# Linear attention of a decoder kernel: the keys' sums from a column of ones beside the values

## The chip, the cores and the metric

The kernel runs on the 8 cores of one Trainium2 chip, as two dies of four cores (0 to 3 and 4 to 7). The cores don't talk to each other. Each computes the whole of the early stages for its own order of the rows, and its own 64 of the 512 positions in the late ones. The metric is the device time in microseconds of the slowest core.

## What is computed

A decoder of two layers in post-norm form: every sub-layer adds its result to x and normalises. The change lies in the first of six sub-layers, linear attention over 4 sequences of 512 positions with 512 features in 16 heads of 32, all in f32:

```python
Q = relu(x @ Wq.T + bq);  K = relu(x @ Wk.T + bk);  V = x @ Wv.T + bv
Q, K = Q * decay, K * decay                 # decay = exp(-pos / n)
KV   = einsum('bhnd,bhne->bhde', K, V)      # 32 x 32 per head
Ksum = K.sum(axis=n)                        # 32 per head
Z    = 1 / (einsum('bhnd,bhd->bhn', Q, Ksum) + 1e-6)
out  = einsum('bhnd,bhde->bhne', Q, KV) * Z
x    = layernorm(x + out @ Wo.T + bo)
```

Behind it come softmax cross-attention, a ternary feed-forward, gated delta attention, retention and a gene feed-forward. None of their code is touched.

## The kernel before

`decoder` calls six stages one after the other. Each opens a block in which the five engines run their own instruction lists, and loads are issued by the stage that needs them; cross-attention's first loads (L408) are issued when the block of linear attention has ended. The eight banks of PSUM (128 partitions x 512 f32) are shared by all stages. Order between engines comes from semaphores, counted by the class `Steps`: every engine has a list of step names in program order, `step(name)` adds one to the engine's semaphore, and `now(b, name)` is the value that it has once that step of batch b is done.

`linear_attention` (L80) runs over the four sequences ("batches", B). D = 512 features are KT = 4 blocks of P = 128, and 512 positions are TPB = 4 tiles of 128. In one batch:

- TensorE makes the queries (L147), transposed: features on partitions, one bank per block of features. ScalarE adds the bias and applies relu (L242 and L252), GpSimd multiplies by the decay (L281) into q_t.
- TensorE makes the keys (L171, banks 4 to 7), with positions on partitions. VectorE adds the bias (L296), ScalarE applies relu and decay (L257) into k_tok.
- TensorE makes the values (L181, banks 0 to 3). VectorE adds the bias (L300) into v_tok, [128, 4 tiles, 512].
- Then come the products over the positions. For each block j of 128 features, four matmuls accumulate k_tok's block against v_tok's block into bank 4, columns j * 128 on (L191); the step is `kv`. Sixteen more with the same stationary blocks take a 128 x 128 square of ones as the moving operand, into bank 5 (L196, step `ksum`): each of their 128 columns holds the keys' sums.
- VectorE copies both banks out (L307), kv first, and multiplies by a mask of the heads (squares[:, C_HEADS]), for a block of 128 features holds four heads and only the diagonal 32 x 32 pieces count.
- `ratio(j)` (L200) multiplies kv and ksum with q_t: numerator (L203) and denominator (L204), in two banks. TensorE waits for VectorE's `ksum` first, then for GpSimd's `q_decay`. ScalarE adds 1e-6 (L262), VectorE takes the reciprocal (L312) and multiplies (L314) into out_t. Behind the first two ratios TensorE makes the first queries of the next batch.
- TensorE applies Wo (L221) into banks 4 to 7; VectorE adds x and bias (L319), takes the statistics (L322, L324) and normalises into x_tok (L327, L329). GpSimd has prepared x plus bias (L285).

SP loads the first x_t and all weights at the start, then the x_t of batches 1 to 3 (L137), each after the last values of the batch that used the buffer before (`v3` of two batches back). GpSimd's first work waits for the whole of x_tok to have landed. The engine lists are written out by hand; no planner orders them.

Of the kernel before, what the change touches and what calls it, by code (L numbers as in the profile page):

```python
# [22 lines left out]
ALU = mybir.AluOpType  # L23
# [3 lines left out]
P = 128  # L27
CORES = 8
B, SEQ, D = 4, 512, 512
OWN = SEQ // CORES  # L30
OWN_TILES = B * OWN // P
KT = D // P
TPB = SEQ // P
# [37 lines left out]
def each(name, n):  # L71
    return [f"{name}{i}" for i in range(n)]
# [7 lines left out]
def linear_attention(nc, A, x_tok, squares, columns, psum):  # L80
# [7 lines left out]
    with ExitStack() as ctx:  # L88
        def sb(name, shape, dt=F32):
            return ctx.enter_context(nc.sbuf_tensor("la_" + name, shape, dt))  # L90
# [3 lines left out]
        b_k, b_v, b_o = (sb(n, [P, D]) for n in ("b_k", "b_v", "b_o"))  # L94
        decay_row, decay_col = sb("decay_row", [P, SEQ]), sb("decay_col", [P, TPB])
        x_t = [sb(f"x_t{d}", [P, KT, SEQ]) for d in range(2)]
        q_t, q_relu = sb("q_t", [P, KT, SEQ]), sb("q_relu", [P, KT, SEQ])
        k_lin, k_tok, v_tok = (sb(n, [P, TPB, D]) for n in ("k_lin", "k_tok", "v_tok"))
        kv, ksum = sb("kv", [P, KT, P]), sb("ksum", [P, KT, P])
        z_t, out_t = sb("z_t", [P, KT, SEQ]), sb("out_t", [P, KT, SEQ])  # L100
        x_bias, y = sb("x_bias", [P, TPB, D]), sb("y", [P, TPB, D])
# [3 lines left out]
        def sem(name):  # L105
            return ctx.enter_context(nc.semaphore("la_" + name))
# [3 lines left out]
        w_q_in, w_k_in, w_v_in, w_o_in, b_q_in = (sem(n) for n in ("w_q_in", "w_k_in", "w_v_in", "w_o_in", "b_q_in"))  # L110

        pe_first, act_first = Steps(sem("pe_first"), ["q0"]), Steps(sem("act_first"), ["q_relu0"])
        pe_did = Steps(sem("pe_did"), each("q", KT)[1:] + each("k", TPB) + each("v", TPB) + ["kv", "ksum"]
                       + each("ratio", KT) + each("y", TPB))
        act_did = Steps(sem("act_did"), each("q_relu", KT)[1:] + each("k_relu", TPB) + each("z_eps", KT) + each("std", TPB))
        pool_did = Steps(sem("pool_did"), each("q_decay", KT) + each("x_bias", TPB))
        dve_did = Steps(sem("dve_did"), each("k_lin", TPB) + each("v_lin", TPB) + ["kv", "ksum"]
                        + [s + str(j) for j in range(KT) for s in ("z", "out")]
                        + [s + str(j) for j in range(TPB) for s in ("res", "stats", "moments")]
                        + [s + str(j) for j in range(TPB) for s in ("rstd", "norm")])  # L120
# [20 lines left out]
        def _(pe):  # L141
# [16 lines left out]
            for b in range(0, B):  # L158
# [7 lines left out]
                for j in range(TPB):  # L166
# [3 lines left out]
                    for c in range(KT):  # L170
                        mm = pe.matmul(psum[4 + j][:, :], x_t[b % 2][:, c, j * P:(j + 1) * P], w_k[:, c, :],  # L171
                                       start=c == 0, stop=c == KT - 1)
# [13 lines left out]
                pe.wait_ge(squares_in, 16)  # L186
                pe.wait_ge(*act_did.now(b, f"k_relu{TPB - 1}"))
                pe.wait_ge(*dve_did.now(b, f"v_lin{TPB - 1}"))
                for j in range(KT):
                    for c in range(TPB):  # L190
                        mm = pe.matmul(psum[4][:, j * P:(j + 1) * P], k_tok[:, c, j * P:(j + 1) * P],  # L191
                                       v_tok[:, c, j * P:(j + 1) * P], start=c == 0, stop=c == TPB - 1)
                mm.then_inc(*pe_did.step("kv"))
                for j in range(KT):
                    for c in range(TPB):
                        mm = pe.matmul(psum[5][:, j * P:(j + 1) * P], k_tok[:, c, j * P:(j + 1) * P],  # L196
                                       squares[:, C_ONES, :], start=c == 0, stop=c == TPB - 1)
                mm.then_inc(*pe_did.step("ksum"))

                def ratio(j):  # L200

# [2 lines left out]
                    pe.matmul(psum[j % 2 * 2 + 1][:, :], ksum[:, j, :], q_t[:, j, :], start=True, stop=True) \  # L204
                        .then_inc(*pe_did.step(f"ratio{j}"))

                pe.wait_ge(*dve_did.now(b, "ksum"))
                for j in range(2):
                    ratio(j)
                if b + 1 < B:  # L210
# [59 lines left out]

        @block.gpsimd
        def _(pool):
            pool.sem_inc(*pool_did.start())
            pool.wait_ge(rows_in, 96)
            pool.wait_ge(tokens_in, 16)
            for b in range(0, B):
                for j in range(KT):
                    pool.wait_ge(*(act_did.now(b, f"q_relu{j}") if j else act_first.now(b, "q_relu0")))

                    pool.wait_ge(*pe_did.before(b, f"ratio{j}"))  # L280
                    pool.tensor_tensor(q_t[:, j, :], q_relu[:, j, :], decay_row[:, :], ALU.mult) \  # L281
                        .then_inc(*pool_did.step(f"q_decay{j}"))
                for j in range(TPB):
                    pool.wait_ge(*dve_did.before(b, f"res{j}"))
                    pool.tensor_tensor(x_bias[:, j, :].unsqueeze(1), x_tok[:, bass.ds(b * TPB + j, 1), :],  # L285
                                       b_o[:, :].unsqueeze(1), ALU.add).then_inc(*pool_did.step(f"x_bias{j}"))

        @block.vector
        def _(dve):
            dve.sem_inc(*dve_did.start())  # L290
            dve.wait_ge(rows_in, 96)
            for b in range(0, B):
# [4 lines left out]
                        .then_inc(*dve_did.step(f"k_lin{j}"))  # L297
                for j in range(TPB):
                    dve.wait_ge(*pe_did.now(b, f"v{j}"))
                    dve.tensor_tensor(v_tok[:, j, :], psum[j][:, :], b_v[:, :], ALU.add) \  # L300
                        .then_inc(*dve_did.step(f"v_lin{j}"))


                dve.wait_ge(squares_in, 16)
                for name, dst, bank in (("kv", kv, 4), ("ksum", ksum, 5)):
                    dve.wait_ge(*pe_did.now(b, name))
                    dve.tensor_tensor(dst[:, :, :], psum[bank][:, :].rearrange("p (j e) -> p j e", e=P),  # L307
                                      squares[:, C_HEADS, :].unsqueeze(1).to_broadcast([P, KT, P]), ALU.mult) \
                        .then_inc(*dve_did.step(name))
                for j in range(KT):  # L310
                    dve.wait_ge(*act_did.now(b, f"z_eps{j}"))
                    dve.reciprocal(z_t[:, j, :], z_t[:, j, :]).then_inc(*dve_did.step(f"z{j}"))  # L312
# [2521 lines left out]
```

## Time and profile before

| what | us |
|---|---|
| median of the three runs shown | 2655.57 |
| the three runs | 2807.63, 2655.57, 2617.6 |
| the profiled execution's own time | 2630.26 |
| its span, core 6, the slowest | 2628.7 |
| fastest core's span in it | 2599.0 |
| TensorE matmul busy, core 6 | 2210.2 (84%) |
| VectorE, ScalarE, GpSimd busy | 1404.9, 1175.1, 705.5 |

The span runs from a core's first instruction to its last; the execution's own time includes what lies around it. Durations and starts in the rows are those of core 6 in the profiled execution. PE is TensorE's matmuls, PEld its weight loads, DVE VectorE, ACT ScalarE, POOL GpSimd, SPq the queue of SyncE. Every f32 matmul leaves two records, so 64 matmuls are x128. Matmuls are pipelined: the mean ns of one record is longer than the distance between the starts of two.

### The profile page before, as it was taken

What the parts mean: (1) busy time and instruction counts of PE and PEld (TensorE: products, weight loads), DVE (VectorE), ACT (ScalarE), POOL (GpSimd) and SP (SyncE); (2) the same over time, 40 slices, a digit from 0 to 9 for tenths busy, and PEclk for the clock granted to TensorE, in tenths of its full rate; (3) what the DMA queues carried; (4) which work ended last, traced back from release to release, by engine and by line L of the source; (5) the groups of instructions that cost most, each with busy time, mean ns of one, the idle gap of its engine ahead of it and who ended that gap; (6) DMA issues with size and microseconds to landing.
All of it is one profiled execution on the core that took longest, in us unless ns stands there. A gap on an engine that the chain in (4) does not pass through costs nothing. (4 is left out here: it accounts for less than half of the span.)

```text
span 2628.7 us, 45595 instructions; the slowest of 8 cores (2599.0 to 2628.7 us)
## 1 busy us (share of the span) xinstructions
PE 2210.2 (84%) x13754; PEld 1411.0 (54%) x13762; DVE 1404.9 (53%) x2872; ACT 1175.1 (45%) x2610; POOL 705.5 (27%) x1306
## 2 busy tenths in 40 slices
PE   7999799874666587989899999999999999988784
PEld 3444344432333264666566666666666666666462
DVE  0444455775677533555555555555555555552325
ACT  1111156664666524454545555555545555552111
POOL 1111011111666402233324242424242424241000
PEclk9999877987788778899999999999999999986787
DMA  6000041100000010111111111111111111112610
GB/s 199 1 17 0 16 160 33 31 23 16 1 1 1 1 51 19 44 44 29 45 44 44 28 44 45 44 29 44 45 44 28 44 44 36 38 25 87 184 45 8
DMA packets 169579, 110.49 MB, mean 42 GB/s; under 512 B 74368, under 2 KB 150272, under 8 KB 166016
## 3 DMA queue, kind: packets, MB, share of 16 engines
q1 hardware_dynamic: 167616, 97.87, 13.4%
q10 hardware_dynamic: 1728, 9.71, 1.2%
q8 instruction: 120, 1.97, 0.3%
q14 instruction: 115, 0.94, 0.1%
HBM read 87.10 MB, written 19.92 MB: 41 GB/s over the span
## 5 line engine op out<-in xcount | busy, mean ns | idle before, releaser
L1387 PE MATMUL bank<-da_x_t,da_weights 128*128 128x512 f32 x1024 | 538.1, 623 | 12.2 <-DVE da_conv_q L2029 9.6
L1888 POOL TENSOR_TENSOR da_outer_product<-da_blocks_in,da_blocks_inv 64x15 f32<-64x15 f32 (+7 forms) x480 | 137.1, 286 | 785.1 <-DMA da_blocks_in<-da_grams 719.7
L1959 DVE SCALAR_TENSOR_TENSOR da_conv<-bank,da_taps,da_conv 128x511 f32<-128x511 f32 (+2 forms) x384 | 285.9, 745 | 44.5 <-ACT da_conv L1683 17.0
L1387 PEld LDWEIGHTS bank<-da_x_t,da_weights 128*128 128x128 f32 x1024 | 170.1, 198 | 78.6 <-issue 76.2
L1966 DVE SCALAR_TENSOR_TENSOR da_kv<-da_kv,da_conv 128x512 f32<-128x512 f32 x128 | 95.9, 749 | 160.2 <-ACT da_kv L1690 160.2
L1892 POOL TENSOR_TENSOR da_blocks_inv<-da_blocks_inv,da_outer_product 64x15 f32<-64x15 f32 (+7 forms) x480 | 138.6, 289 | 69.7 <-POOL da_outer_product L1888 1.3
L1690 ACT ACTIVATE da_kv<-da_conv 128x512 f32<-128x512 f32 x128 | 80.7, 630 | 169.5 <-DVE da_conv L1959 168.1
L850 PE MATMUL bank<-w_tern,tf_xq_t 128*128 128x352 bf16 x512 | 105.3, 366 | 39.0 <-DVE tf_h L1036 38.9
L527 ACT ACTIVATE xa_probs<-bank,xa_neg_max 128x512 f32<-128x512 f32 x128 | 87.0, 684 | 87.5 <-DVE xa_neg_max L611 84.6
L611 DVE TENSOR_REDUCE xa_neg_max<-bank 128x1 f32<-128x512 f32 x128 | 82.3, 684 | 74.3 <-PE bank L448 74.2
L1524 PE MATMUL bank<-da_rest,da_kn 128*128 128x128 f32 x384 | 68.6, 303 | 53.9 <-ACT da_rest L1742 53.3
L458 PEld LDWEIGHTS bank<-squares,xa_probs 128*128 128x128 f32 x512 | 62.2, 153 | 92.3 <-issue 92.3
L1524 PEld LDWEIGHTS bank<-da_rest,da_kn 128*128 128x128 f32 x384 | 57.9, 203 | 93.0 <-issue 92.9
L458 PE MATMUL bank<-squares,xa_probs 128*128 128x128 f32 x512 | 79.8, 305 | 31.8 <-DVE xa_probs_t L623 28.2
L1865 POOL TENSOR_TENSOR da_gm<-squares,da_g_log 128x512 f32<-128x512 f32 x64 | 67.0, 1054 | 142.2 <-PE bank L1447 92.9
L1732 ACT ACTIVATE da_y<-bank 32x128 f32<-32x128 f32 x128 | 34.5, 269 | 152.5 <-PE bank L1473 150.9
L850 PEld LDWEIGHTS bank<-w_tern,tf_xq_t 128*128 128x128 bf16 x512 | 53.7, 111 | 86.3 <-issue 53.5
L448 PE MATMUL bank<-xa_ctx_tok,xa_x_scaled 64*128 64x512 f32 x256 | 88.3, 775 | 13.6 <-DMA xa_ctx_tok<-ctx_dram 10.5
L1683 ACT ACTIVATE da_conv<-bank,da_taps 128x512 f32<-128x512 f32 x128 | 88.0, 687 | 25.9 <-PE bank L1387 25.9
L1690 ACT ACT_TABLE_LOAD x62 | 79.5, 1283 | 38.9 <-DVE da_conv L1959 38.4
L811 POOL TENSOR_SCALAR tf_h<-tf_h 128x1408 f32<-128x1408 f32 x16 | 79.0, 4938 | 53.1 <-ACT tf_h L943 52.5
L2041 DVE SCALAR_TENSOR_TENSOR da_rhs<-bank,da_neg_decay,da_v_tok 128x128 f32<-128x128 f32 x192 | 58.4, 343 | 56.4 <-PE bank L1530 55.8
(352 smaller groups left out, 4900.8 us busy)
## 6 DMA issues: line engine op xcount, KB each, us to landing
da_weights<-qkvz_dram SPq DMA_DIRECT2D x16, 1024.0 KB, 8.0
da_grams<-da_n_t SPq DMA_DIRECT2D x32, 512.0 KB, 3.2
da_u<-da_inverses SPq DMA_DIRECT2D x32, 512.0 KB, 4.5
raw<-gate_t_dram ACTq DMA_DIRECT2D x4, 1408.0 KB, 13.4
la_x_t<-x_t_dram SPq DMA_DIRECT2D x4, 1024.0 KB, 10.7
x_tok<-x_dram SPq DMA_DIRECT2D x1, 4096.0 KB, 28.4
xa_ctx_tok<-ctx_dram SPq DMA_DIRECT2D x16, 256.0 KB, 3.0
xa_ctx_t<-ctx_tiles_dram SPq DMA_DIRECT2D x16, 256.0 KB, 2.7
```

Source lines behind the costliest of these rows:

```text
L448: mm = pe.matmul(score_bank(j, g)[:, :], x_scaled[t % 2][rows, j * P:(j + 1) * P], ctx_tok[t % 2][rows, :], start=True, stop=True)
L458: mm = pe.transpose(turn_bank[g][:, j * P:(j + 1) * P], probs[t % 2][:, g, j, n * P:(n + 1) * P], ident)
L527: act.activation(probs[t % 2][:, g, j, :], score_bank(j, g)[:, :], ACT.Exp, bias=neg_max[t % 2][:, j, g:g + 1], accum_out=total[t % 2][:, ...
L850: mm = pe.matmul(psum[k % 2 * 2 + up][:, 0:CHUNK], xq_t[s][:, c, :], gate_w(c, up, k), start=c == 0, stop=c == KT - 1)
L1387: mm = pe.matmul((k_bank, v_bank)[n][:, :], weights[h % 2][:, c, K + n, :], x_t[:, c, b, :], start=c == 0, stop=c == KT - 1)
L1524: pe.matmul(first[s], kn[s][i % DEEP][:, c, :], rest[s][:, :], start=True, stop=True) \
L1683: act.activation(conv[s][:, n, :], (k_bank, v_bank)[n][:, :], ACT.Copy, scale=taps[:, h, (K + n) * TAPS + 3:(K + n) * TAPS + 4]).then_inc( ...
L1690: act.activation(kv[s][:, n, :], conv[s][:, n, :], ACT.Tanh, scale=0.5) \
L1888: pool.tensor_tensor(product, blocks_in[:, 0:j, j:j + 1].to_broadcast(shape), blocks_inv[:, j:j + 1, j:Z0].to_broadcast(shape), ALU.mult) \
L1892: pool.tensor_tensor(blocks_inv[:, 0:j, j:Z0], blocks_inv[:, 0:j, j:Z0], product, ALU.subtract) \
L1959: dve.scalar_tensor_tensor(conv[s][:, n, k:SEQ], (k_bank, v_bank)[n][:, 0:SEQ - k], taps[:, h, (K + n) * TAPS + 3 - k:(K + n) * TAPS + 4 - k],
L1966: dve.scalar_tensor_tensor(kv[s][:, n, :], kv[s][:, n, :], 1.0, conv[s][:, n, :], ALU.add, ALU.mult) \
```

## The change

v_tok gets 129 columns per block of features, [128, 4 tiles, 4 blocks, 129], and GpSimd sets column 128 of each once, at the start of its list (step `ones`, semaphore pool_first). The copy of v (L300) writes 128 of each 129 columns. The products of keys and values are 129 wide, so that column 128 of each block is the keys' sum. Four blocks of 129 don't fit into a bank of 512, so blocks 0 and 1 go to bank 4 and blocks 2 and 3 to bank 5, with a step for each (`kv0`, `kv1`). The 16 products with the square of ones are gone. VectorE copies out each bank in two operations, kv (two blocks of 128) and ksum, which reads the one column 128 times over; both multiply by the mask as before. The ratios wait for `ksum1`. The contents of kv and ksum are those of before.

```diff
-        k_lin, k_tok, v_tok = (sb(n, [P, TPB, D]) for n in ("k_lin", "k_tok", "v_tok"))
+        k_lin, k_tok, v_tok = sb("k_lin", [P, TPB, D]), sb("k_tok", [P, TPB, D]), sb("v_tok", [P, TPB, KT, P + 1])
...
-        pe_did = Steps(sem("pe_did"), each("q", KT)[1:] + each("k", TPB) + each("v", TPB) + ["kv", "ksum"]
+        pe_did = Steps(sem("pe_did"), each("q", KT)[1:] + each("k", TPB) + each("v", TPB) + ["kv0", "kv1"]
                        + each("ratio", KT) + each("y", TPB))
...
+        pool_first = Steps(sem("pool_first"), ["ones"])
...
-        dve_did = Steps(sem("dve_did"), each("k_lin", TPB) + each("v_lin", TPB) + ["kv", "ksum"]
+        dve_did = Steps(sem("dve_did"), each("k_lin", TPB) + each("v_lin", TPB) + ["kv0", "ksum0", "kv1", "ksum1"]
...
                 pe.wait_ge(squares_in, 16)
                 pe.wait_ge(*act_did.now(b, f"k_relu{TPB - 1}"))
                 pe.wait_ge(*dve_did.now(b, f"v_lin{TPB - 1}"))
+                pe.wait_ge(*pool_first.now(0, "ones"))
                 for j in range(KT):
                     for c in range(TPB):
-                        mm = pe.matmul(psum[4][:, j * P:(j + 1) * P], k_tok[:, c, j * P:(j + 1) * P],
-                                       v_tok[:, c, j * P:(j + 1) * P], start=c == 0, stop=c == TPB - 1)
-                mm.then_inc(*pe_did.step("kv"))
-                for j in range(KT):
-                    for c in range(TPB):
-                        mm = pe.matmul(psum[5][:, j * P:(j + 1) * P], k_tok[:, c, j * P:(j + 1) * P],
-                                       squares[:, C_ONES, :], start=c == 0, stop=c == TPB - 1)
-                mm.then_inc(*pe_did.step("ksum"))
+                        mm = pe.matmul(psum[4 + j // 2][:, j % 2 * (P + 1):(j % 2 + 1) * (P + 1)], k_tok[:, c, j * P:(j + 1) * P],
+                                       v_tok[:, c, j, :], start=c == 0, stop=c == TPB - 1)
+                    if j % 2:
+                        mm.then_inc(*pe_did.step(f"kv{j // 2}"))
...
-                pe.wait_ge(*dve_did.now(b, "ksum"))
+                pe.wait_ge(*dve_did.now(b, "ksum1"))
...
-            pool.sem_inc(*pool_did.start())
+            for e in (pool_did, pool_first):
+                pool.sem_inc(*e.start())
+            pool.memset(v_tok[:, :, :, P:P + 1], 1.0).then_inc(*pool_first.step("ones"))
             pool.wait_ge(rows_in, 96)
...
-                    dve.tensor_tensor(v_tok[:, j, :], psum[j][:, :], b_v[:, :], ALU.add) \
+                    dve.tensor_tensor(v_tok[:, j, :, 0:P], psum[j][:, :].rearrange("p (j e) -> p j e", e=P),
+                                      b_v[:, :].rearrange("p (j e) -> p j e", e=P), ALU.add) \
...
-                for name, dst, bank in (("kv", kv, 4), ("ksum", ksum, 5)):
-                    dve.wait_ge(*pe_did.now(b, name))
-                    dve.tensor_tensor(dst[:, :, :], psum[bank][:, :].rearrange("p (j e) -> p j e", e=P),
-                                      squares[:, C_HEADS, :].unsqueeze(1).to_broadcast([P, KT, P]), ALU.mult) \
-                        .then_inc(*dve_did.step(name))
+                for n in range(KT // 2):
+                    dve.wait_ge(*pe_did.now(b, f"kv{n}"))
+                    both = psum[4 + n][:, 0:2 * (P + 1)].rearrange("p (j e) -> p j e", e=P + 1)
+                    for name, dst, src in (("kv", kv, both[:, :, 0:P]), ("ksum", ksum, both[:, :, P:P + 1].to_broadcast([P, 2, P]))):
+                        dve.tensor_tensor(dst[:, 2 * n:2 * n + 2, :], src,
+                                          squares[:, C_HEADS, :].unsqueeze(1).to_broadcast([P, 2, P]), ALU.mult) \
+                            .then_inc(*dve_did.step(f"{name}{n}"))
```

## Rows read from the trace of the kernel before

**Rows 1.** Spans and granted TensorE clock of the cores.

```profile
core 1: 2599.0 us, clock 0.917
...
core 6: 2628.7 us, clock 0.901
```

**Rows 2.** Stretches of core 6: us, then PE, PEld, DVE, ACT, POOL busy, clock, DMA.

```profile
0.00:320.10 320.10, 282.97 (x832) 139.00 (x832) 129.34 (x152) 39.20 (x65) 40.70 (x36) 0.98 0.15 44
320.10:650.00 329.90, 263.08 (x1364) 124.91 (x1364) 200.19 (x350) 192.12 (x404) 43.33 (x35) 0.81 0.17 56
650.00:1000.00 350.00, 229.22 (x1148) 133.02 (x1156) 212.42 (x451) 184.05 (x269) 158.96 (x54) 0.78 0.04 10
```

**Rows 3.** TensorE's groups by line, 0 to 320.1 us: busy us, mean ns | idle before.

```profile
L203 PE MATMUL bank<-la_q_t,la_kv 128*128 128x512 f32 x32 | 16.9, 611 | 8.2 <-DVE la_ksum L307 4.2 <-DVE la_out_t L314 3.6
...
L191 PE MATMUL bank<-la_v_tok,la_k_tok 128*128 128x128 f32 x128 | 15.2, 277 | 3.8 <-DVE la_v_tok L300 3.8
L196 PE MATMUL bank<-squares,la_k_tok 128*128 128x128 f32 x128 | 14.9, 275 | 0.0
```

**Rows 4.** Timeline of the first batch: start, length, engine, line, what; TensorE, then VectorE.

```profile
62.12 3.81 PE L191 MATMUL bank<-la_v_tok,la_k_tok 128*128 128x128 f32 x32 [0.94 <-DVE la_v_tok L300]
65.76 3.74 PE L196 MATMUL bank<-squares,la_k_tok 128*128 128x128 f32 x32
70.55 1.10 PE L203 MATMUL bank<-la_q_t,la_kv 128*128 128x512 f32 x2 [1.05 <-DVE la_ksum L307]
...
61.28 0.69 DVE L300 TENSOR_TENSOR la_v_tok<-bank,la_b_v 128x512 f32<-128x512 f32 x1 [2.74 <-PE bank L181]
66.03 0.69 DVE L307 TENSOR_TENSOR la_kv<-bank,squares 128x512 f32<-128x512 f32 x1 [4.06 <-PE bank L191]
69.61 0.69 DVE L307 TENSOR_TENSOR la_ksum<-bank,squares 128x512 f32<-128x512 f32 x1 [2.88 <-PE bank L196]
```

**Rows 5.** Timeline of the last batch, TensorE.

```profile
277.50 3.81 PE L191 MATMUL bank<-la_v_tok,la_k_tok 128*128 128x128 f32 x32 [0.94 <-DVE la_v_tok L300]
...
285.94 1.10 PE L203 MATMUL bank<-la_q_t,la_kv 128*128 128x512 f32 x2 [1.06 <-DVE la_ksum L307]
...
293.18 1.10 PE L203 MATMUL bank<-la_q_t,la_kv 128*128 128x512 f32 x2 [3.57 <-DVE la_out_t L314]
```

**Rows 6.** Timeline of TensorE in delta attention.

```profile
1324.71 2.07 PE L1547 MATMUL bank<-da_x_t,da_weights 128*128 128x268 f32 x8
1326.62 0.59 PE L1387 MATMUL bank<-da_x_t,da_weights 128*128 128x512 f32 x1
```

**Rows 7.** Timeline of VectorE in delta attention.

```profile
1316.80 0.42 DVE L1997 TENSOR_TENSOR da_t<-bank,da_t 128x256 f32<-128x256 f32 x1 [1.17 <-PE bank L1486]
1317.14 0.41 DVE L1999 TENSOR_TENSOR da_u<-bank,da_u 128x256 f32<-128x256 f32 x1
```

**Rows 8.** VectorE's groups by line, 0 to 320.1 us.

```profile
L312 DVE RECIPROCAL la_z_t<-la_z_t 128x512 f32<-128x512 f32 x16 | 53.6, 3348 | 12.9 <-ACT la_z_t L262 12.4
...
L300 DVE TENSOR_TENSOR la_v_tok<-bank,la_b_v 128x512 f32<-128x512 f32 x16 | 11.1, 691 | 43.6 <-PE bank L181 43.6
...
L307 DVE TENSOR_TENSOR la_ksum<-bank,squares 128x512 f32<-128x512 f32 x4 | 2.8, 692 | 11.5 <-PE bank L196 11.5
```

**Rows 9.** GpSimd's groups by line, 0 to 320.1 us.

```profile
L281 POOL TENSOR_TENSOR la_q_t<-la_q_relu,la_decay_row 128x512 f32<-128x512 f32 x16 | 20.9, 1314 | 215.1 <-ACT la_q_relu L242 102.4 <-ACT la_q_relu L252 71.4 <-DMA x_tok<-x_dram 41.4
...
L2774 POOL MEMSET const-float32-1.0<- 128x1 f32 x1 | 0.1, 103 | 0.0
```

**Rows 10.** Loads of x_t (L137), and the next stage's first load and product.

```profile
L137 SPq DMA_DIRECT2D la_x_t<-x_t_dram x3: 368/368/932, 31.1 to 133.0; - x3
...
DMA to landing us min/median/max: 5.1/5.1/16.5
...
320.11 0.34 SPq L408 DMA_DIRECT2D xa_ctx_tok<-ctx_dram  x1
...
323.39 2.08 PE L448 MATMUL bank<-xa_ctx_tok,xa_x_scaled 64*128 64x512 f32 x4 [10.51 <-DMA xa_ctx_tok<-ctx_dram]
```

## The prediction

> **What bounds the kernel now.** I read the cores first. The time is that of the slowest core, number 6: 2628.7 us at a mean granted clock of 0.901, while core 1 takes 2599.0 us at 0.917 [rows 1]. All eight run the same program, so some 30 us lie between cores that differ in clock. Then I cut core 6 into four stretches: linear attention ends at 320.1 us, and TensorE has work for 282.97 of these; its clock there is 0.98, practically the higher level (2.4 GHz), against 0.81 and 0.78 in the two stretches behind [rows 2].
>
> The groups by line, of TensorE in linear attention, show what fills it. The products of keys and values (L191) are 128 records, 15.2 us, and the products with ones (L196) again 128 records, 14.9 us (64 matmuls each; every f32 matmul leaves two records). Once the first data are there, the engine waits 4.2 us on the ksum copy (L307), 3.8 us on the last v_tok (L300) and 3.6 us on an out_t [rows 3]. So TensorE bounds the stage, and a product taken away from between two of its waits should shorten it.
>
> The timeline of the first batch gives the piece in which everything happens: L191 starts at 62.12, L196 at 65.76, VectorE's two copies at 66.03 and 69.61, and the first ratio (L203) at 70.55 [rows 4]. In the last batch the same piece runs from 277.50 to 285.94 [rows 5]: 8.43 and 8.44 us. It recurs once per batch, four times, unchanged.
>
> **The change part by part.**
>
> *The products with ones go.* L191 and L196 start 3.64 us apart [rows 4], and both hold 32 records, so a record costs 3.64 / 32 = 114 ns. Removing 32 of them takes 3.64 us from each batch. They are on the path: the ratios can't start without ksum, and the kv copy at 66.03 is done at 66.72, hidden behind them [rows 4].
>
> *A moving row is 129 long instead of 128.* By proportion a record costs 114 / 128 = 0.9 ns more, 32 of them 0.03 us. No row has a 129-wide product, or one whose rows start 516 bytes apart. From below, nothing: the record has room that I don't know. From above I take the 268-wide record, (1326.62 - 1324.71) / 8 = 239 ns [rows 6], which would add 32 x (239 - 114) = 4.0 us per batch. I take 0.03 us, as 268-wide records at 239 ns and 128-wide ones at 114 ns lie near one line through the width (0.89 us per 1000 columns either way), and that leaves no step for an odd width.
>
> *VectorE's copies.* Before, one 512-wide copy (0.69 us) stands between the last product and the ratio; the other is hidden. Now there are four 256-wide copies. kv0 and ksum0 start when the first bank is done, and lie beside the second bank's 16 records (16 x 114 ns = 1.82 us): a pair of 256-wide operations that read PSUM starts at 1316.80 and ends at 1317.14 + 0.41 = 1317.55, so 0.75 us [rows 7], and is hidden with 1.07 us to spare. Without that cover it would cost its 0.75 us. The pair for kv1 and ksum1 stands on the path: 0.75 in place of 0.69, so +0.06 us. The bound below is one 256-wide copy, 0.42 - 0.69 = -0.27 us; above, as ksum now reads one PSUM column 128 times over, which no row shows, two copies as long as the present 512-wide ones, +0.69 us. I take +0.06, the nearest row.
>
> *The copy of v.* It writes rows of 128 with a gap behind each. The copies at L307 already read and write in four runs of 128 and take 692 ns, the plain one at L300 691 ns [rows 8]. Nothing, then, from below and as my value; from above, were it to take twice as long, 0.69 us, and only for the last of a batch's four, as VectorE waits 2.7 us for TensorE ahead of each (43.6 us for 16) [rows 8].
>
> *The new wait.* pool_first is waited for in front of the first product, behind the wait for the last v_tok. TensorE sees its semaphore at once, as the memset stands ahead of everything on GpSimd: GpSimd's first real work waits 41.4 us for x_tok, and a small memset takes about 0.1 us [rows 9]. A strided one of 16 elements could take 1 us and still be done 55 us early. But an instruction that waits takes time in the queue: after the v_tok copy ends (61.28 + 0.69 = 61.97) L191 starts at 62.12, 0.15 us later, with no further wait behind the one for v_tok; after the ksum copy ends (70.30) L203 starts at 70.55, 0.25 us later, and there one more wait (q_decay, long satisfied) stands between [rows 4]. So I charge 0.10 us per batch; bounds 0 and 0.25. Queued behind it are only the products themselves.
>
> By the Trainium skill (Perfetto Trace Analysis, "Identifying Dependency Chains") further waits of an instruction can be separate semaphore instructions in front of it. The 0.15 against 0.25 us agree; if such a wait cost nothing the saving would be 0.4 us more in all.
>
> *Queues and transfers.* No DMA is issued or moved. SP's wait for x_t of batch b+1 hangs on v3 of the batch before, not on kv; those three transfers land in 5.1 to 16.5 us, the first issued at 31.1 [rows 10], and are wanted some 40 us later. x_tok has landed after GpSimd's 41.4 us of waiting, and the 16 q_decay take 20.9 us [rows 9], so the four of batch 0 are done at about 47, far ahead of the ratio. v_tok grows by 64 bytes per partition; only linear attention's later buffers move.
>
> *What comes behind.* From the first ratio on everything is counted from that ratio: z_eps on ScalarE, the reciprocals of 3.35 us (16, 53.6 us in all) [rows 8], the wait of 3.6 us for out_t in the last batch [rows 5]. These stay the same length and shift earlier. The next stage issues its own loads when the block ends (320.11, first product at 323.39) [rows 10], so it shifts as a whole.
>
> *Sum per batch:* -3.64 + 0.03 + 0.06 + 0.10 = -3.45 us; four batches: **-13.8 us**, and no engine takes it back. The profiled execution took 2630.3 us (span 2628.7, 1.6 around it), so 2616.5 by its own base. It is one of several: the runs shown are 2617.6, 2655.6 and 2807.6, median 2655.6. The profiled one and the two runs within 1.5% of the lowest have a mean of (2617.6 + 2630.3 + 2655.6) / 3 = 2634.5; that is the best base for another set of runs. **Forecast 2621 us** (2634.5 - 13.8 = 2620.7), 0.5% less: well inside the 2% that a measurement of this kernel can tell from no change. From the median shown it would be 2641.8.
>
> The bounds of the unknown terms, all at once: at worst -3.64 + 4.0 + 0.69 + 0.69 + 0.25 = +2.0 us per batch, +8 us in all; at best -3.64 - 0.27 = -3.9, -15.6 us in all.
>
> **The rivals.**
>
> *A, the clock takes it back (other side).* The place is 320 to 1000 us, where the granted clock is 0.81 and 0.78 [rows 2]. Between cores 1 and 6 a difference of 0.016 goes with 29.7 us [rows 1], so 0.001 is worth 1.9 us. The gain of 13.8 us is gone when the slowest core's mean clock comes out 0.0074 lower; at 0.010 lower the time is 2634.5 - 13.8 + 18.6 = **2639 us**, 5 us slower than the base. For it: the spread among cores is twice this, and the runs shown differ by 38 us with nothing changed. Against it: nothing in the change drives it; the ones products are 15 us of 2629, and TensorE stays as full as before on either side. As chance it can also go the other way.
>
> *B, the odd row is slow.* If products with rows of 129 from 516-byte steps take the upper bound of 239 ns a record, the batch is 4.0 - 3.45 = 0.5 us longer and the time 2634.5 + 2.2 = **2637 us**. The break-even lies at 114 + 3450 / 32 = 222 ns a record. By the Trainium skill (SBUF — State Buffer, "Door 1: The DMA port swizzle") PSUM is accessed in units of two fp32 values, SBUF in units of 16 bytes, and a pattern that is not contiguous there slows matmuls down. Each output here is contiguous, though three of four rows begin off a 16-byte line and the second of a bank off an 8-byte one; one more unit per row would be lost in rounding. Against B in the rows: the line through 128 and 268 columns above.
>
> *C, the tail on VectorE grows.* If the broadcast ksum read is slow, ksum1 costs up to 0.69 us more and the next wait is still L203's on VectorE: -3.45 + 0.63 = -2.82 per batch, time 2634.5 - 11.3 = **2623 us**. This moves the forecast little.
>
> *D, the change doesn't shorten the path*, because kv1 waits for something else. The waits in front are the same as before, the last of them v_tok's, so I see no candidate; time 2634.
>
> **How the numbers follow.** The forecast (with C, which differs by 2.5 us) 0.72; A 0.20, B 0.06, D 0.02. The base is less certain than the step: 2617.6 - 15.6 = 2602 at one end and, with the best core's clock, some us less, so I put the low end at 2596. The high end is 2655.6 + 8 for bad terms on the high base, and 2 us of clock: 2666. Faster by over 2% would need 53 us, nearly four times the term removed: 0.05, all of it base. Slower by over 2%: 0.05, by clock on top of A. Within 2%: 0.90.
>
> **What would show it.** Right: 128 records fewer on TensorE at the product lines; the piece from the first product to the first ratio 5.0 us long (8.43 - 3.64 + 0.03 + 0.06 = 4.9, and the wait of 0.10 ahead of it); records about 115 ns apart; TensorE idle before L203 near 1.1 us; two DVE copies of about 0.42 us before the ratio, in 0.75 us; L191 0.25 us after the end of the last v_tok copy; linear attention's end at 306.3 instead of 320.1 us. Wrong: records over 130 ns apart (B), the pair on VectorE over 1 us (C), or the stage 13.8 us shorter and the span not, with a lower granted clock behind 320 us (A). A whole-kernel time outside 2596 to 2666 would refute the base rather than the step.

## The result, and the profile after

| | before | changed |
|---|---|---|
| median of six runs | 2664.3 us | 2599.3 us |
| lowest run | 2616.1 us | 2593.1 us |
| the profiled execution | 2630.3 us | 2597.9 us |
| ratio of the comparison | | 0.9926, 95% interval 0.9900 to 0.9951 |

Six runs of before and six of the changed kernel hold some in which the cores of one die run at a lower clock, and the ratio leaves these out: it compares 2616.1 and 2617.6 with 2593.1 to 2600.6, so 0.74% or 19 us, with an interval from 13 to 26 us. By the bound of 2% that is no difference; by its own interval the kernel is faster.

The cores view of the changed kernel, slowest and another:

```profile
core 3: 2596.4 us, clock 0.909
core 4: 2586.5 us, clock 0.920
```

TensorE's groups by line in linear attention (busy us, mean ns | idle before). They answer to [rows 3]; L191 is L193 now, L203 is L201:

```profile
L201 PE MATMUL bank<-la_q_t,la_kv 128*128 128x512 f32 x32 | 17.9, 642 | 8.5 <-DVE la_ksum L310 4.5 <-DVE la_out_t L317 3.6
...
L193 PE MATMUL bank<-la_v_tok,la_k_tok 128*128 128x129 f32 x128 | 15.2, 277 | 4.2 <-DVE la_v_tok L300 4.2
```

The products with ones are gone, the others are 128 records as before, at a mean of 277 ns as before, with 129 columns. TensorE waits 4.5 us for ksum instead of 4.2, and 4.2 us for v_tok instead of 3.8.

The first batch, as a timeline of TensorE and then VectorE (start, length, engine, line, what). It answers to [rows 4]:

```profile
63.09 3.81 PE L193 MATMUL bank<-la_v_tok,la_k_tok 128*128 128x129 f32 x32 [1.05 <-DVE la_v_tok L300]
68.02 1.10 PE L201 MATMUL bank<-la_q_t,la_kv 128*128 128x512 f32 x2 [1.12 <-DVE la_ksum L310]
...
75.27 1.10 PE L201 MATMUL bank<-la_q_t,la_kv 128*128 128x512 f32 x2
...
62.15 0.69 DVE L300 TENSOR_TENSOR la_v_tok<-bank,la_b_v 128x512 f32<-128x512 f32 x1 [2.74 <-PE bank L182]
65.22 0.42 DVE L310 TENSOR_TENSOR la_kv<-bank,squares 128x256 f32<-128x256 f32 x1 [2.38 <-PE bank L193]
65.56 0.41 DVE L310 TENSOR_TENSOR la_ksum<-bank,squares 128x256 f32<-128x256 f32 x1
67.01 0.42 DVE L310 TENSOR_TENSOR la_kv<-bank,squares 128x256 f32<-128x256 f32 x1 [1.03 <-PE bank L193]
67.35 0.41 DVE L310 TENSOR_TENSOR la_ksum<-bank,squares 128x256 f32<-128x256 f32 x1
```

The piece from the first product to the first ratio is 68.02 - 63.09 = 4.93 us; it was 8.43. VectorE's first pair (65.22 to 65.97) lies beside the second bank's products, the second pair takes from 67.01 to 67.76, 0.75 us. The v_tok copy ends at 62.84, and the products start 0.25 us later, where it was 0.15. The third ratio (75.27) stands 7.25 us behind the first, for it waits for out0 as before.

The end of the stage, TensorE, which answers to [rows 5, 10]:

```profile
268.28 3.81 PE L193 MATMUL bank<-la_v_tok,la_k_tok 128*128 128x129 f32 x32 [1.05 <-DVE la_v_tok L300]
273.21 1.10 PE L201 MATMUL bank<-la_q_t,la_kv 128*128 128x512 f32 x2 [1.12 <-DVE la_ksum L310]
...
280.45 2.04 PE L201 MATMUL bank<-la_q_t,la_kv 128*128 128x512 f32 x2 [3.57 <-DVE la_out_t L317]
282.29 1.92 PE L202 MATMUL bank<-la_q_t,la_ksum 128*128 128x512 f32 x2
284.00 4.66 PE L219 MATMUL bank<-la_w_o,la_out_t 128*128 128x512 f32 x8
...
312.06 3.78 PE L451 MATMUL bank<-xa_ctx_tok,xa_x_scaled 64*128 64x512 f32 x8 [11.39 <-DMA xa_ctx_tok<-ctx_dram]
```

In the fourth batch the first ratio is at 273.21 in place of 285.94. The wait for out_t is still 3.57 us, and behind it records take twice as long for a while (2.04 and 1.92 us for two, against 1.02): the granted clock drops to its lower level, 1.2 GHz. That takes (2.04 - 1.10) + (1.92 - 1.02) + (4.66 - 3.60) = 2.9 us on this core. On core 6 before, a drop of the same kind came later, in the last 24 records of L221, and took 2.3 us (12.76 us where 10.46 is usual). The next stage's first load, the sign that I had named for the end of the stage, is issued at 308.84 on this core: 306.3 was foreseen, and 320.11 was core 6's before, so 11.3 us earlier between these two cores. The mean over all cores, below, is the better measure.

The new memset on GpSimd, 0.13 us, over at 1.34 us:

```profile
1.21 0.13 POOL L273 MEMSET la_v_tok<- 128x16 f32 x1 [0.52 <-POOLq L2777]
```

For the whole, I cut every trace at the first product of each stage (delta attention ends at the first product of its output part) and took the mean over the eight cores (worked out from the starts in the traces; us). The experiments ran on three chips, numbered 1 to 3:

| kernel (chip of the experiments) | linear attention | cross-attention | ternary stage | delta attention |
|---|---|---|---|---|
| before, the profile of the prediction | 306.7 | 301.9 | 292.0 | 1525.2 |
| changed | 292.5 | 294.6 | 290.5 | 1519.1 |
| before_again (1) | 306.1 | 295.4 | 292.0 | 1515.2 |
| after_again (1) | 293.4 | 293.7 | 290.3 | 1518.1 |
| ones_back (1) | 306.6 | 297.5 | 290.7 | 1519.9 |
| wide256 (2) | 310.2 | 294.7 | 290.5 | 1518.5 |
| early_again (2) | 291.8 | 293.9 | 290.4 | 1519.2 |
| best (2) | 287.7 | 294.5 | 290.5 | 1522.3 |
| best_again (3) | 291.2 | 294.3 | 290.7 | 1519.0 |
| pool_only (3) | 314.2 | 294.0 | 292.7 | 1522.4 |
| dve_split (3) | 313.3 | 294.1 | 290.4 | 1522.2 |

The profiles of early_ratio (1), wait_ahead (2) and after_third (3) are left out, as some of their cores had a lowered clock through much of linear attention; what their other cores show stands with each experiment.

Linear attention is 14.2 us shorter, where 13.8 were worked out. But the two profiled executions differ by 32 us, and the rest lies in stages that the change doesn't touch: 7.3 us in cross-attention, 1.5 in the ternary stage, 6.1 in delta attention. The stretch from 324 to 616 us of the kernel before, core 1 and then core 6 (columns as in [rows 2]), shows what the first of these was:

```profile
324.00:616.00 292.00, 229.89 (x1292) 109.98 (x1292) 190.79 (x333) 182.32 (x389) 34.44 (x31) 0.90 0.19 62
...
324.00:616.00 292.00, 248.63 (x1292) 116.94 (x1288) 187.69 (x324) 180.06 (x383) 34.30 (x30) 0.84 0.18 57
```

and the same stretch of the changed kernel, 11 us earlier:

```profile
313.00:605.00 292.00, 228.10 (x1297) 109.43 (x1298) 189.70 (x334) 183.79 (x392) 38.10 (x32) 0.90 0.18 59
...
313.00:605.00 292.00, 234.31 (x1292) 110.71 (x1292) 188.31 (x326) 181.98 (x388) 34.34 (x30) 0.89 0.20 61
```

Core 6 of before had a granted clock of 0.84 there, core 1 one of 0.90, and the changed kernel has 0.90 and 0.89. So part of the 32 us was the profiled execution's own.

### The profile page after: what moved, and what is told of

Read it like the earlier page. It is cut to its first block and busy times, and to the rows that moved or that the text cites. A ratio compares the mean times of both kernels' runs of the same rounds, so it can differ in the third digit from the quotient of the medians.

```text
span 2596.4 us, 45361 instructions; the slowest of 8 cores (2580.1 to 2596.4 us)
## 1 busy us (share of the span) xinstructions
PE 2175.3 (84%) x13634; PEld 1386.2 (53%) x13634; DVE 1410.8 (54%) x2880; ACT 1173.2 (45%) x2610; POOL 703.7 (27%) x1307
## 5 line engine op out<-in xcount | busy, mean ns | idle before, releaser
L461 PE MATMUL bank<-squares,xa_probs 128*128 128x128 f32 x512 | 74.6, 290 | 36.5 <-DVE xa_probs_t L626 30.7
L451 PE MATMUL bank<-xa_ctx_tok,xa_x_scaled 64*128 64x512 f32 x256 | 83.7, 738 | 14.2 <-DMA xa_ctx_tok<-ctx_dram 11.4
## 6 DMA issues: line engine op xcount, KB each, us to landing
la_x_t<-x_t_dram SPq DMA_DIRECT2D x4, 1024.0 KB, 11.3
```

The source lines that it names most:

```text
L451: mm = pe.matmul(score_bank(j, g)[:, :], x_scaled[t % 2][rows, j * P:(j + 1) * P], ctx_tok[t % 2][rows, :], start=True, stop=True)
L461: mm = pe.transpose(turn_bank[g][:, j * P:(j + 1) * P], probs[t % 2][:, g, j, n * P:(n + 1) * P], ident)
```

## The experiments

Ratios are to the kernel before on the same chip, and the expectations name the chips 1 to 3 as calls.

### The kernel before, against itself

> The kernel before, unchanged, against itself. It measures what a comparison can tell and gives a second profile. Theory 1 (the change is worth the products removed from TensorE's path, 14 us, and what the measured ratio of 0.9926, some 19 us, holds beyond it is the granted clock from run to run): ratio 1.000 within 0.003; linear attention from TensorE's first product to the first of cross-attention 306.7 us in the mean of the cores, within 1.5; cross-attention anywhere from 294 to 310 us, with the clock; the ternary stage 290 to 293. Theory 2 (the removed products also buy a better clock in the stages behind): cross-attention stays at 302 and the ternary stage at 292 us in the mean of the cores.

Measured: ratio 0.9967, interval 0.9924 to 1.0011, just beyond the 0.003 that I allowed. So a comparison of this kernel can be off by 0.3%, and 19 us against 14 us can't be told apart in one. Linear attention 306.1 us, as foreseen. Cross-attention fell from 301.9 to 295.4 us with nothing changed: theory 2 is out for that stage. Delta attention fell too, from 1525.2 to 1515.2 us, below the changed kernel's 1519.1, so its 6.1 us aren't the change's either. The ternary stage stood at 292.0 again.

### The changed kernel again, twice

> The changed kernel, unchanged, once more. Theory 1: linear attention 292.5 us within 1.5, so 14 us shorter than before; ratio to before 0.993 to 0.996, nearer to 0.9947 (13.8 of 2617) than to 0.9926; the stages behind as long as those of the kernel before in the same call, within 3 us each for cores at the same clock. Theory 2: ratio 0.9926 or below, cross-attention again at 295 and the ternary stage again at 290.5 us, 1.5 us shorter than before's on every core.

Measured: ratio 0.9921 (0.9891 to 0.9952), under the 0.993 to 0.996 of theory 1, though its interval reaches into them. Linear attention took 293.4 us, 12.7 less than before_again. Cross-attention 293.7, within 2 us of before's. The ternary stage 290.3 us, again 1.7 less than before's and on every core (289.8 to 290.8 against 291.2 to 292.6). This last belongs to theory 2, the lengths of the other stages to theory 1; the ratio alone can't decide.

> The changed kernel a third time, on the same chip as best_again. Theory 1: ratio to before 0.9947 within 0.003, linear attention 14 us shorter than in pool_only and dve_split of this call, wherever the clock is undisturbed.

Measured: ratio 0.9955 (0.9930 to 0.9980). In its profile the clock was lowered in linear attention on cores 0 to 3, on 0 and 1 so far that the stage took 327 and 328 us. Cores 4 to 7 had a clock of 1.00 between 60 and 280 us and took 295.1 to 298.4 us, where pool_only and dve_split, on the same chip and cores, took 309.4 to 312.1: means of 296.9 against 311.7 and 309.8, so 13 to 15 us less, as foreseen. The three ratios, 0.9926, 0.9921 and 0.9955, have a mean of 0.9934, 17 us.

### The products with ones put back

```diff
                 pe.wait_ge(*pool_first.now(0, "ones"))
+                for j in range(KT):
+                    for c in range(TPB):
+                        pe.matmul(psum[7][:, j * P:(j + 1) * P], k_tok[:, c, j * P:(j + 1) * P],
+                                  squares[:, C_ONES, :], start=c == 0, stop=c == TPB - 1)
```

> The changed kernel with the 16 products with ones put back ahead of the 129-wide ones, into bank 7, where nobody reads them; all else as changed. They are work without use. Theory 1: 32 records at 114 ns per batch, 3.64 us, 14.6 us in all on linear attention (307 us), the whole back at 0.999 to 1.001 of before, and the stages behind unchanged. Theory 2: the same 14.6 us, and cross-attention and the ternary stage lose what the change gave them, 5 us or more together. Rival (records with a constant moving operand hide in the weight loads): under 10 us.

Measured: ratio 0.9982 (0.9950 to 1.0013); just under the 0.999 that I had named; linear attention 306.6 us, 13.2 more than after_again on the same chip. The timeline of TensorE:

```profile
63.46 3.81 PE L193 MATMUL bank<-squares,la_k_tok 128*128 128x128 f32 x32 [1.05 <-DVE la_v_tok L304]
67.10 3.74 PE L197 MATMUL bank<-la_v_tok,la_k_tok 128*128 128x129 f32 x32
71.96 1.10 PE L205 MATMUL bank<-la_q_t,la_kv 128*128 128x512 f32 x2 [1.12 <-DVE la_ksum L314]
```

The first 32 records (the ones) take from 63.46 to 67.10, 3.64 us, and the rest of the piece is 4.86: together 8.50, against 4.93 in the changed kernel. So the products with ones cost 3.57 us per batch and not 3.64 (8.50 in three batches of the four, 8.59 in the other, on every core). The difference is the first record behind an idle stretch: 184 ns lie between its start and the next, 112 ns between the others, and whichever product comes first pays it. Cross-attention (297.5 us) was 2 to 4 us longer, by two cores of one die (304.8 and 306.6 us, at a granted clock of 0.84); the six others, at 0.89 to 0.90, took 292 to 298. With the ones' columns still there, wide256, pool_only and dve_split have 294.0 to 294.7 us, as the kernels without them: the clock of that stage doesn't go with the products. The ternary stage stayed at 290.7. So their removal is not what shortens the ternary stage, and the rival "they hide in the weight loads" is out.

### 256 columns instead of 129

```diff
-        k_lin, k_tok, v_tok = sb("k_lin", [P, TPB, D]), sb("k_tok", [P, TPB, D]), sb("v_tok", [P, TPB, KT, P + 1])
+        k_lin, k_tok, v_tok = sb("k_lin", [P, TPB, D]), sb("k_tok", [P, TPB, D]), sb("v_tok", [P, TPB, KT, 2 * P])
...
-            pool.memset(v_tok[:, :, :, P:P + 1], 1.0).then_inc(*pool_first.step("ones"))
+            pool.memset(v_tok[:, :, :, P:2 * P], 1.0).then_inc(*pool_first.step("ones"))
```

with PSUM's columns and VectorE's reads to match.

> The changed kernel with 128 columns of ones behind each block of v instead of one, so 64 products of 256 columns in place of 64 of 129, and no product with ones by itself; ksum is copied from the 128 columns. As many columns in all as the kernel before, in half the instructions. Theory 1 (the cost follows the columns): a record 2.0 times as long, 213 to 230 ns, 3.2 to 3.7 us more per batch, linear attention at 306 us and the time at 0.998 to 1.001 of before. Rival (the cost follows the number of matmuls and their weight loads): a record under 150 ns, and the time stays at 0.993.

Measured: ratio 1.0000 (0.9967 to 1.0033). The timeline of TensorE:

```profile
67.45 7.14 PE L193 MATMUL bank<-la_v_tok,la_k_tok 128*128 128x256 f32 x32 [1.05 <-DVE la_v_tok L300]
75.72 1.10 PE L201 MATMUL bank<-la_q_t,la_kv 128*128 128x512 f32 x2 [1.12 <-DVE la_ksum L310]
```

32 records take 7.14 us against 3.81; between the starts of two lie 216 ns, where 128 and 129 columns both have 112 (medians over all batches, from the traces). The piece to the first ratio is 8.27 us, nearly the 8.43 of before, with half as many matmuls and weight loads. The cost follows the columns, nearly: 0.84 ns each with 256 and 0.88 with 128. The 129th column itself costs nothing that shows, where I had counted 0.03 us per batch; why is not shown. The stage took 310.2 us, not 306, at the lower clock of this chip (below); the piece is 8.27 - 4.93 = 3.34 us longer per batch, within the 3.2 to 3.7 foreseen.

### The order of the waits

```diff
+                pe.wait_ge(*pool_first.now(0, "ones"))
                 pe.wait_ge(squares_in, 16)
                 pe.wait_ge(*act_did.now(b, f"k_relu{TPB - 1}"))
                 pe.wait_ge(*dve_did.now(b, f"v_lin{TPB - 1}"))
-                pe.wait_ge(*pool_first.now(0, "ones"))
```

> The changed kernel with TensorE's wait for pool_first ahead of the waits for k_relu and v_lin instead of behind them. Theory (an instruction that waits and is long satisfied still takes its time in the queue when it stands last): the idle time of TensorE ahead of the first product falls from 1.05 to 0.94 us in each batch, 0.4 us in all; nothing else moves. Rival (the 1.05 has to do with the 129-wide row or the strided copy of v): it stays at 1.05.

```profile
71.31 4.52 PE L193 MATMUL bank<-la_v_tok,la_k_tok 128*128 128x129 f32 x32 [0.94 <-DVE la_v_tok L300]
```

The idle time ahead of the first product is 0.94 or 0.95 us in all four batches on every core, as in the kernel before, against 1.05, and the rival is out (the length of 4.52 us is that of a lowered clock on this core, and says nothing of the wait). So 0.11 us per batch for a wait that is satisfied long before and stands last; moved ahead of a real wait it costs nothing.

### The ratios after ksum0

```diff
-                pe.wait_ge(*dve_did.now(b, "ksum1"))
+                pe.wait_ge(*dve_did.now(b, "ksum0"))
```

> The changed kernel, but TensorE waits for ksum0 instead of ksum1 ahead of the first two ratios, which only read blocks 0 and 1 of kv and ksum; ratio 2 still comes behind ksum1, as it waits for out0. Theory 1 (TensorE bounds the stage; the wait of 1.12 us ahead of the ratios is on the path): the wait falls to 0.1 to 0.3 us, 3.5 to 4.2 us off linear attention, so about 288.5 us there and ratio to before 0.991 to 0.994. Rival (VectorE's reciprocals bound what follows, and the first one waits as long): the wait moves to the place where TensorE waits for out0, and linear attention stays at 292 us.

> The kernel of early_ratio again, for a profile at an undisturbed clock: its first one had a lowered clock on cores 2, 3, 6 and 7 in linear attention, and of its other cores three stood at 287.1 to 287.9 us there. Theory 1: TensorE starts the first ratio within 0.3 us of the last product, and the stage takes 286.5 to 290 us on every core. Rival (the wait moves to out0): 290 to 294 us.

Measured: ratio 0.9930 (0.9886 to 0.9975) in the first, on the chip where the changed kernel had 0.9921: no difference to it by the times. The timeline of early_again's TensorE:

```profile
68.37 3.81 PE L193 MATMUL bank<-la_v_tok,la_k_tok 128*128 128x129 f32 x32 [1.05 <-DVE la_v_tok L300]
72.02 1.02 PE L201 MATMUL bank<-la_q_t,la_kv 128*128 128x512 f32 x2
...
75.45 3.60 PE L148 MATMUL bank<-la_x_t,la_w_q 128*128 128x512 f32 x8
79.19 1.10 PE L201 MATMUL bank<-la_q_t,la_kv 128*128 128x512 f32 x2
```

The first ratio starts 3.65 us after the first product instead of 4.93, 1.28 us per batch gained, and the wait for out0 hasn't grown: from the first queries (75.45) to the third ratio (79.19) it is 3.74 us, as in the changed kernel (71.53 and 75.27). The rival with the reciprocals is out. Linear attention took 291.8 us nevertheless (289.5 to 294.1 over the cores), above the 286.5 to 290 that I expected. early_ratio's profile shows the gain where the clock between 20 and 60 us was 1.00: its cores 0, 1, 4 and 5 took 287.1 to 289.7 us, where the changed kernel took 290.2 to 294.5 on the same chip, 5.4 us less in the mean for 5.1 worked out. In early_again that clock was lower, as its windows show; first after_again, core 0 (columns as in [rows 2]):

```profile
20.00:60.00 40.00, 39.82 (x92) 17.25 (x90) 4.91 (x8) 6.92 (x9) 9.86 (x8) 1.00 0.55 180
```

then early_again, core 0:

```profile
20.00:60.00 40.00, 40.00 (x83) 17.19 (x82) 4.15 (x6) 6.92 (x9) 9.84 (x8) 0.87 0.61 193
```

A clock of 0.87 against 1.00 in 40 us full of products is 40 x 0.13 = 5 us. All kernels on chips 2 and 3 have 0.82 to 0.93 there, on every core, and those on chip 1 have 1.00 (four cores of early_ratio aside): it is the chip or its moment, not the kernel. Stages are to be compared on one chip only.

### Three waits of TensorE put ahead or later

```diff
+                pe.wait_ge(*pool_first.now(0, "ones"))
                 pe.wait_ge(squares_in, 16)
                 pe.wait_ge(*act_did.now(b, f"k_relu{TPB - 1}"))
-                pe.wait_ge(*dve_did.now(b, f"v_lin{TPB - 1}"))
-                pe.wait_ge(*pool_first.now(0, "ones"))
+                pe.wait_ge(*dve_did.now(b, f"v_lin{TPB - 2}"))
                 for j in range(KT):
                     for c in range(TPB):
+                        if j == 0 and c == TPB - 1:
+                            pe.wait_ge(*dve_did.now(b, f"v_lin{c}"))
...
-                pe.wait_ge(*dve_did.now(b, "ksum1"))
+                pe.wait_ge(*dve_did.now(b, "ksum0"))
```

> The changed kernel with three waits of TensorE put later or ahead: pool_first ahead of the others, v_lin3 only ahead of the first matmul that reads tile 3 (three matmuls earlier need v_lin2 alone), and ksum0 in place of ksum1 ahead of the ratios. Theory 1: per batch 0.1 us, 3 x 2 x 0.114 = 0.68 us and 0.8 to 1.1 us, so 6.3 to 7.5 us in all; linear attention at 283.5 to 287 us and ratio to before about 0.990. Rival (VectorE's reciprocals or v_lin3 itself bound the batch): no more than 4 us, 0.9915 or above.

> The kernel of best again, beside the changed kernel on one chip. In its first profile the piece from the last v product to the first ratio was 3.92 us, against 5.98 in the changed kernel, so 2.06 us per batch and 8.2 us in all. Theory 1: linear attention 8 us shorter than after_third's, about 284 to 285 us where the clock is undisturbed, ratio to before 0.991 to 0.992. Rival (the shorter waits are given back by a lower clock): the same shorter pieces, and a stage less than 5 us shorter.

The timeline of best's TensorE:

```profile
64.37 0.83 PE L195 MATMUL bank<-la_v_tok,la_k_tok 128*128 128x129 f32 x6
65.47 3.14 PE L195 MATMUL bank<-la_v_tok,la_k_tok 128*128 128x129 f32 x26 [0.28 <-DVE la_v_tok L302]
68.45 1.02 PE L203 MATMUL bank<-la_q_t,la_kv 128*128 128x512 f32 x2
```

Six records start at once, TensorE then waits 0.28 us for the last v_tok, and the first ratio stands 4.08 us after the first product, without the 1.05 us of waiting ahead of it. From the start of the last record of the v products to the first ratio it is 9.98 us before, 6.57 in the changed kernel, 5.29 with the ratios early and 4.51 here, in every batch and core with an undisturbed clock: 2.06 us per batch less than in the changed kernel, 8.2 in all. Linear attention was 287.7 us in best, just above the 283.5 to 287 expected and 4.1 less than early_again's on the same chip, for 3.1 worked out. That agreement is in part luck: on cores 0 to 3, 7.3 us less, the clock from 20 to 60 us was 0.93 against 0.87; on cores 4 to 7, at 0.91 to 0.92 in both, only 0.9 us. In best_again it was 291.2 us in the mean, not the 284 to 285 that I expected; on cores 4 to 7, the ones that were undisturbed in after_third too, 288.6 against 296.9, so 8.3 us less for 8.2 worked out. By the times, 0.9916 (0.9883 to 0.9949) on chip 2, which is also what I had named for the rival (0.9915 or above), and 0.9926 (0.9901 to 0.9951) on chip 3, where the changed kernel had 0.9955: 8 us apart there, but with intervals that overlap. That this version beats the changed kernel is shown in the pieces, not in the whole.

### The ternary stage

In pool_only the kernel before gets one memset and one semaphore more on GpSimd. In dve_split each of its two copies at L307 is made in two halves:

```diff
-        dve_did = Steps(sem("dve_did"), each("k_lin", TPB) + each("v_lin", TPB) + ["kv", "ksum"]
+        dve_did = Steps(sem("dve_did"), each("k_lin", TPB) + each("v_lin", TPB) + ["kv0", "kv", "ksum0", "ksum"]
...
-                    dve.tensor_tensor(dst[:, :, :], psum[bank][:, :].rearrange("p (j e) -> p j e", e=P),
-                                      squares[:, C_HEADS, :].unsqueeze(1).to_broadcast([P, KT, P]), ALU.mult) \
-                        .then_inc(*dve_did.step(name))
+                    for n in range(2):
+                        dve.tensor_tensor(dst[:, 2 * n:2 * n + 2, :], psum[bank][:, 2 * n * P:(2 * n + 2) * P].rearrange("p (j e) -> p j e", e=P),
+                                          squares[:, C_HEADS, :].unsqueeze(1).to_broadcast([P, 2, P]), ALU.mult) \
+                            .then_inc(*dve_did.step(name if n else name + "0"))
```

> The kernel before with one memset (128 x 16, into a tile of its own that nobody reads) and one semaphore more on GpSimd, nothing else. The ternary stage took 292 us on all cores in two profiles of before, and 290.5 in every kernel made from the changed one. If the one instruction more in GpSimd's list is the cause, it takes 290.5 here; if not, 292.

> The kernel before with each of VectorE's two copies of kv and ksum made in two halves, 256 wide, so eight instructions more on VectorE in all, as in the changed kernel. Path: 0.06 us more per batch ahead of the ratio, so linear attention within 0.5 us of before's 306.5. If the number of instructions in VectorE's list is the cause of the shorter ternary stage, that takes 290.5 us here; if not, 292.

First product of the ternary stage and of the next, core 1 of pool_only, 292.2 us apart:

```profile
629.62 0.58 PE L843 MATMUL bank<-tf_ident,tf_xq 128*128 128x128 bf16 x4 [23.46 <-ACT tf_xq L917]
...
921.79 1.51 PE L1346 MATMUL bank<-squares,x_tok 128*128 128x128 f32 x6 [10.58 <-issue]
```

and of dve_split, 290.6 us apart:

```profile
631.20 0.58 PE L840 MATMUL bank<-tf_ident,tf_xq 128*128 128x128 bf16 x4 [21.96 <-ACT tf_xq L914]
...
921.82 1.51 PE L1343 MATMUL bank<-squares,x_tok 128*128 128x128 f32 x6 [10.58 <-issue]
```

Over the cores 292.2 to 293.0 us in the one and 290.3 to 290.6 in the other. Linear attention took 314.2 and 313.3 us, at the lowered clock of that chip, and not the 306.5 of before; the 0.06 us per batch show in the piece, which is 10.04 us from the last record of the v products to the first ratio, where before has 9.98, in every batch and core. The ternary stage was 292.0 us in both profiles of before and 290.3 to 290.7 in every profile of the table with four copies per batch. So splitting the copies, eight instructions more on VectorE in the first stage, shortens a stage that is otherwise the same by 1.6 us against before and 2.3 against pool_only. That part of the gain is real and belongs to the change, by way of its four copies per batch. It is shown by one profile of dve_split, on eight cores; why VectorE's list has this effect was not tried.

## Why the prediction was right and wrong

**Removed products, right in kind, a little too dear.** Counted -3.64 us per batch, the distance between the starts of the two groups; ones_back is 3.57 longer than the changed kernel. The 114 ns per record held a share of the first record's 184; the others are 112 apart.

**The long row, right in kind, a little too dear.** Counted 0.03 us, measured nothing: 112 ns per record with 128 and with 129 columns. Rival B is out, and the bound of 239 ns was far off. By the Trainium skill (SBUF — State Buffer, "Door 1: The DMA port swizzle") access patterns in PSUM that aren't contiguous slow matmuls down. The rows here are contiguous and only begin off its units of 16 and 8 bytes, and the trace shows no cost of that: 112 ns as before.

**The copies, right.** +0.06 counted; a pair takes 0.75 us, and TensorE's wait for it 1.12 instead of 1.05. Rival C, that the broadcast read is slow, is out: the ksum copies take 0.41 us. The copy of v takes 0.69 with its gaps.

**The new wait, right.** 0.10 counted, 0.11 measured, and gone in wait_ahead.

**The sum.** -3.45 us per batch counted, -3.41 measured (6.57 - 9.98), so 13.6 us in all against 13.8. From the measured terms it is -3.57 + 0 + 0.06 + 0.11 = -3.40. That the count came so near is a little luck: 0.07 too much for the removed products stood against 0.03 for a column that costs nothing. Rival D is out. Linear attention came out 14.2 and 12.7 us shorter in the two pairs, with the drop of the clock in its last batch now here, now there.

**"No engine takes it back", and nothing adds to it: missed.** The ternary stage, counted as shifted whole, is 1.5 us shorter. With it the change is worth 15.1 us, or 0.58% of 2617, which lies in all three intervals; what the ratios show beyond it (mean 0.9934) is within what before against itself shows (0.9967). Rival A didn't come: the clock behind linear attention was no lower, and the slowest core's mean was 0.909 against 0.901.

**The base, wrong; this is the step that failed.** I took the mean of 2617.6, 2630.3 and 2655.6, 2634.5 us, as "the best base for another set of runs". The comparison sets 2616.1 and 2617.6 against the changed kernel, 2616.8 in the mean, 18 us below my base. 2655.6 is not among them, and the profiled execution had core 6 at 0.84 in cross-attention, as its own windows would have told me: cross-attention took 293.6 to 298.9 us on cores 0 to 3 and 307.4 to 310.3 on cores 4 to 7. From 2616.8 the forecast had been 2603.0; measured were 2593.1 to 2600.6. The later runs of before that comparisons use have medians of 2623.4, 2625.3 and 2624.4 us on the three chips, so the base was 9 to 11 us too high there too. Set against the median that was shown, 2621 spoke of a gain of 1.3% where the working had 0.5%; set against 2616.8, of a kernel 4 us slower; and 0.74% less was measured. The median of 2599.3 lies within the range of 2596 to 2666 only because the range took in the whole spread of the base. Two numbers for one change came from mixing the executions: a difference has to be set against one base, and the headline has to say which.

## What to carry to other kernels

Sums over the contraction come with the product for the price of their columns: a column of ones beside the moving operand replaces a whole second product, as long as the widths fit the banks. Count columns, not matmuls (216 ns a record with 256, 112 with 128), and look for what ends the wait behind them. A wait that is always satisfied belongs in front of the wait that isn't. And before a forecast in absolute time, check that the base's cores and dies agree stage by stage; where a whole-kernel comparison of before with itself gives 0.9967, a gain of half a per cent is proved in the pieces of the trace.

## What was not expected of the hardware

- Eight VectorE instructions more in the first stage shorten the third one by about 2 us on all cores (292.0 us before, 292.7 with GpSimd's memset alone, 290.4 with the copies split). The cause stays open.
- A matmul of 256 columns takes 216 ns a record where 128 take 112 and 129 take 112: the cost per column is nearly the same, and the 129th is free.
- The clock between 20 and 60 us was 1.00 on the cores of one chip and 0.82 to 0.93 on those of two others, for the same work.
